# Third cross attention: row-wise softmax with on-chip transposes, V stationary for two heads, a head-by-head stream over written-out batches

### Which function is being tuned?

```python
xn = layer_norm(x, gamma_x, beta_x)            # context, 512 rows
ln = layer_norm(latents, gamma_l, beta_l)      # tokens, 256 rows
q = (ln @ Wq).reshape(b, m, h, d)
k_x, v_x = split(xn @ Wkv);  k_l, v_l = split(ln @ Wkv)
k = concat([rope_rotate_k(k_x), k_l]);  v = concat([v_x, v_l])
sim = jnp.einsum('bhid,bhjd->bhij', q * d ** -0.5, k)
attn = jax.nn.softmax(sim, axis=-1)
out = jnp.einsum('bhij,bhjd->bhid', attn, v)
return out.reshape(b, m, INNER) @ Wo
```

### Which lines change?

Every score is computed once, in rows, from both float16 halves of the query (two products of 768 columns for each head and half of the rows). VectorE takes the maximum, ScalarE computes Exp with the negated maximum as bias and accumulates the row's sum, GpSimd raises the sum to the power -1 and multiplies the 128x768 tile by it, TensorE transposes the tile block by block into one PSUM bank, and ScalarE copies it out, 512 columns at a time. V is now the weight operand, 64 columns of it, and two heads write to the two halves of one PSUM bank; the result already has the layout for the projection. `l_KH`, the column of ones, the DMA of the maxima, the transposes of the output and VectorE's division are gone. The float16 high halves of the keys are written by ScalarE, and the second copy of the queries by GpSimd, in place of VectorE. Scores run two heads ahead of the transposes, across batches too. The preparation of the next batch is spread over the heads, and its PSUM banks are 6 and 7 alone. All engines' batches are written out, without a hardware loop.

```diff
-        V2 = sb("l2_V", [P, 2, KB2, H2, HD2 + 1], at=l2)
+        V2 = sb("l2_V", [P, 2, KB2, H2, HD2], at=l2)
+        NP2 = 4
+        P2 = sb("l2_P", [P, NP2, QT, NK2], at=l2)
+        PT2 = sb("l2_PT", [P, NP2, KB2, SQ], at=l2)
...
+            def divide(b, h):                                     # GpSimd
+                s = h % NP2
+                pool.wait_ge(S["l2_E"], b * TILES2 + QT * (h + 1))
+                pool.tensor_tensor(rs2[:, s, :], sum2[:, s, :], mone[:], ALU.pow).then_inc(S["l2_rs"], 1)
+                pool.wait_ge(S["l2_rs"], b * H2 + h + 1)
+                pool.nop(nofuse=True)
+                for j in range(QT):
+                    ins = pool.tensor_scalar(P2[:, s, j, :], P2[:, s, j, :], rs2[:, s, j:j + 1], None, ALU.mult)
+                ins.then_inc(S["l2_Pn"], 1)
...
+            def maximum(b, h, j):                                 # VectorE
+                dve.wait_ge(S["l2_S"], b * TILES2 + QT * h + j + 1)
+                s = h % NP2
+                dve.tensor_reduce(nm2[:, s, j:j + 1], s_tile(j), AX.X, ALU.max, negate=True).then_inc(S["l2_max"], 1)
+            def turn(own, b, u, first=False, prepare=True, norm=True):
+                for h in range(H2):
+                    score = prepare or h + AHEAD < H2
+                    if h == 3 and not first:
+                        add(b - 1)
+                    if score:
+                        maximum(b, h + AHEAD, 0)
+                    if h == 0 and norm:
+                        moments(own, b + 2)
+                    if h == 1 and prepare:
+                        query_lows(b + 2, 1 - u)
+                    if h == 2 and prepare:
+                        latent_key_lows(b + 2, 1 - u)
+                    if 4 <= h and prepare:
+                        key_lows(b + 2, 1 - u, h - 4)
+                    if h == 7 and norm:
+                        first_norm(own, b + 2, b + 3)
+                    if score:
+                        maximum(b, h + AHEAD, 1)
+                    if 3 <= h < 7 and prepare:
+                        rotate(b + 2, h - 3)
+                    if h == 7 and norm:
+                        second_norm(b + 3)
...
+            def exponential(b, h, j):                             # ScalarE
+                act.wait_ge(S["l2_max"], b * TILES2 + QT * h + j + 1)
+                s = h % NP2
+                act.activation(P2[:, s, j, :], s_tile(j), ACT.Exp, bias=nm2[:, s, j:j + 1],
+                               accum_out=sum2[:, s, j:j + 1]).then_inc(S["l2_E"], 1)
+            def transposed(b, h, k, first=False):
+                if k == 0 and h % 2 == 0 and not (first and h < 4):
+                    act.wait_ge(S["l2_AV"], b * NC2 + h // 2 - 1)
+                n = h * (KB2 // 2) + k
+                act.wait_ge(S["l2_T"], b * GROUPS2 + n + 1)
+                act.activation(PT2[:, h % NP2, 2 * k:2 * k + 2, :], bk(0).rearrange("p (k q) -> p k q", q=SQ),
+                               ACT.Copy).then_inc(S["l2_PT"], 1)
...
+                    transposed(b, h, 0, first)
+                    if 4 <= h and prepare:
+                        key_highs(b + 2, 1 - u, h - 4)
+                    if score:
+                        exponential(b, h + AHEAD, 0)
+                    if h == 0 and prepare:
+                        tokens(b + 2)
+                    if h == 7 and prepare:
+                        values(b + 2, 1 - u, range(0, 2))
+                    transposed(b, h, 1)
+                    if score:
+                        exponential(b, h + AHEAD, 1)
+                    if h == 7 and prepare:
+                        values(b + 2, 1 - u, range(2, 4))
+                    transposed(b, h, 2)
...
+            def scores(b, u, h, j, first=False):                  # TensorE
...
+                for q, start in ((QHH, True), (QLM, False)):
+                    for cut in (slice(0, 512), slice(512, NK2)):
+                        ins = pe.matmul(s[:, cut], q[:, u, h, j * P:(j + 1) * P], KHL[:, u, h, cut], start=start, stop=not start)
+                ins.then_inc(S["l2_S"], 1)
+            def transposes(b, h, k, first=False):
...
+                if not (first and n == 0):
+                    pe.wait_ge(S["l2_PT"], b * GROUPS2 + n)
+                for a in range(2):
+                    for j in range(QT):
+                        ins = pe.transpose(bk(0)[:, a * SQ + j * P:a * SQ + (j + 1) * P],
+                                           P2[:, h % NP2, j, (2 * k + a) * P:(2 * k + a + 1) * P], ident[:])
+                ins.then_inc(S["l2_T"], 1)
+            def attend(b, u, c, t, first=False):
...
+                for r in range(2):
+                    ins = pe.matmul(bk(1)[HALF[r], 0:SQ], V2[:, u, t, 2 * c + r, :], PT2[:, (2 * c + r) % NP2, t, :],
+                                    start=(t == 0), stop=(t == KB2 - 1))
...
+                for h in range(H2):
+                    ahead(h, 0)
+                    transposes(b, h, 0, first)
+                    values_of_pair(h, 0)
+                    if prepare:
+                        if h == 0:
+                            flip(b + 2)
+                        elif 3 <= h < 7:
+                            keys(b + 2, h - 3, first)
+                        elif h == 7:
+                            values(b + 2, range(0, 2))
+                    ahead(h, 1)
+                    transposes(b, h, 1)
+                    values_of_pair(h, 1)
+                    if h == 0 and prepare:
+                        queries(b + 2)
+                    if h == 1 and prepare:
+                        latent_keys(b + 2)
+                    if h == 2 and not first:
+                        if prepare:
+                            pe.wait_ge(S["l2_Kl"], b + 2)
+                        project(b - 1)
+                    if h == 7 and prepare:
+                        values(b + 2, range(2, 4))
+                    transposes(b, h, 2)
+                    values_of_pair(h, 2)
+                if prepare:
+                    values(b + 2, range(4, KB2))
```

More of the change, by code:

```diff
@@ L1574, in build @@
[L1574 to L1579, removed]
+        NP2 = 4
+        P2 = sb("l2_P", [P, NP2, QT, NK2], at=l2)
+        PT2 = sb("l2_PT", [P, NP2, KB2, SQ], at=l2)
+        nm2 = sb("l2_nm", [P, NP2, QT], at=l2)
+        sum2 = sb("l2_sum", [P, NP2, QT], at=l2)
+        rs2 = sb("l2_rs", [P, NP2, QT], at=l2)
@@ L1586, in norms, with second_norm, copy_queries @@
                 rsqrt(pool, rstd[:, 0:QT + KT], ve[:, 0:QT + KT]).then_inc(S["rstd"], 1)
+            def second_norm(turn):
                 pool.wait_ge(S["l2_ve2"], turn)
                 rsqrt(pool, rstd[:, 6:8], ve[:, 6:8]).then_inc(S["l2_rstd2"], 1)
[L1590 to L1599, removed]
+            def copy_queries(turn, u):
+                pool.wait_ge(S["l2_Q"], turn)
@@ L1600, in copy_keys @@
                 pool.nop(nofuse=True)
                 for r in range(2):
-                    heads(r, slice(r, H2, 2), slice(SK, NK2), 0)
-                for c in range(NC2):
-                    pool.wait_ge(S["l2_K"], NC2 * (turn - 1) + c + 1)
+                    pool.tensor_copy(QHH[HALF[1 - r], u, r::2, :], QHH[HALF[r], u, r::2, :]).then_inc(S["l2_h"], 1)
+                    pool.wait_ge(S["l2_h"], 2 * (turn - 1) + r + 1)
                     pool.nop(nofuse=True)
-                    for r in range(2):
-                        heads(r, 2 * c + r, slice(0, SK), 2 + 2 * c)
@@ L1609, in l2_gpsimd @@
[L1609 to L1626, removed]
+            def divide(b, h):
[7 more added lines that the diff above has]
+                ins.then_inc(S["l2_Pn"], 1)
@@ new lines, in l2_gpsimd @@
+            pool.memset(mone[:], -1.0).then_inc(S["l2_init"], 1)
+            first_norm(1)
+            second_norm(1)
+            first_norm(2)
+            pool.wait_ge(S["rstd"], 4 * B + 2)
+            copy_queries(1, 0)
+            pool.wait_ge(S["l2_init"], 1)
+            divide(0, 0)
+            second_norm(2)
+            divide(0, 1)
+            turn(0, 0)
+            for b in range(1, B - 2):
+                turn(b, b % 2)
+            turn(B - 2, 0, norm=False)
+            turn(B - 1, 1, prepare=False, norm=False)
@@ L1633, in moments, with first_norm, second_norm, query_lows @@
                 stats(dve, own, xtiles(batch) + contexts(batch)).then_inc(S["ve"], 1)
-            def norms(own, batch, turn):
-                ctiles = contexts(batch)
+            def first_norm(own, batch, turn):
                 dve.wait_ge(S["rstd"], 4 * B + turn)
-                normalise(dve, ctiles, cn, at=QT).then_inc(S["l2_cn"], 1)
+                if not (isinstance(turn, int) and turn == 1):
+                    dve.wait_ge(S["l2_lt"], turn - 1)
+                normalise(dve, contexts(batch), cn, at=QT).then_inc(S["l2_cn"], 1)
                 own.step(dve, normalise(dve, xtiles(batch), xn))
-                tiles = [xn[:, j, :] for j in range(QT)]
-                stats(dve, own, tiles, at=6).then_inc(S["l2_ve2"], 1)
```

(183 more changed lines are left out.)

212 lines of the change are left out of this document (60 added, 152 removed).

### Where does the old version spend its time?

One profiled execution on the slowest core, in us unless ns is written; L12 is line 12 of the kernel. 1 busy time (PEld: TensorE's weight loads), 2 busy tenths in 40 slices (PEclk: granted clock), 3 DMA queues, 4 the chain that ended last, 5 costly groups with the idle time before them and its releaser, 6 DMA issues.

```text
span 1649.1 us, 23595 instructions
## 1 busy us (share of the span) xinstructions
PE 1261.1 (76%) x7703; PEld 826.1 (50%) x7707; DVE 1121.4 (68%) x2355; ACT 789.2 (48%) x1291; POOL 244.5 (15%) x237
## 2 busy tenths in 40 slices
PE   2578887885445379999997589979979999867670
PEld 1244454553224334444443247767668678746550
DVE  5887778763878766666666886867857866144557
ACT  1156655564222159999996123433433433334330
POOL 3611111100011200000001012101201011010630
PEclk9999999998557569999998779999999999977895
DMA  6000000000000023343331000000000000000200
GB/s 193 1 1 1 2 1 0 0 1 1 0 0 0 10 93 132 145 146 126 148 137 43 0 1 1 1 2 1 1 2 1 1 1 1 1 0 0 77 25 26
DMA packets 29250, 54.55 MB, mean 33 GB/s; under 512 B 3597, under 2 KB 21306, under 8 KB 25082
## 3 DMA queue, kind: packets, MB, share of 16 engines
q1 hardware_dynamic: 29178, 53.56, 9.5%
HBM read 52.21 MB, written 1.31 MB: 32 GB/s over the span
## 4 chain that ended last, share of the span: by engine, by line
PE 57%; DVE 21%; issue 11%; POOL 5%; ACT 4%; DVEq 0%; SPq 0%; DMA 0%; POOLq 0%; ACTq 0%
PE psum L1922 10%; PE psum L1461 7%; PE psum L1448 3%; PE psum L1450 3%; PE psum L1449 3%; DVE l_QA L544 3%; PE psum L1903 3%; PE psum L861 2%; PE psum L1904 2%; PE psum L1870 2%; POOL rstd L376 2%; PE psum L1883 2%; PE psum L1860 2%; PE psum L1859 2%; PE psum L1842 1%
## 5 line engine op out<-in xcount | busy, mean ns | idle before, releaser
L376 POOL TENSOR_TENSOR rstd<-ve,mhalf 128x2 f32<-128x2 f32 (+3 forms) x52 | 50.2, 965 | 1146.0 <-DVE ve L367 1146.0
L1807 ACT ACTIVATE l_PT<-psum 128x512 f32<-128x512 f32 x192 | 112.4, 596 | 190.1 <-PE psum L1904 189.6
L544 DVE TENSOR_REDUCE l_QA<-psum 128x1 f16<-128x512 f32 x256 | 167.4, 687 | 40.6 <-PE psum L787 40.1
L1922 PEld LDWEIGHTS psum<-l_V,l_PT 128*128 128x128 f32 x1536 | 182.4, 192 | 17.1 <-issue 10.0
L1922 PE MATMUL psum<-l_V,l_PT 128*128 128x65 f32 x1536 | 184.2, 271 | 0.0
L666 ACT ACTIVATE l_PT<-psum 128x1024 f32<-128x1024 f32 x128 | 130.8, 1029 | 65.2 <-PE psum L845 64.2
L1685 DVE TENSOR_REDUCE l_nm<-psum 128x1 f32<-128x768 f32 x128 | 118.4, 953 | 47.2 <-PE psum L1884 45.0
L1538 DVE SCALAR_TENSOR_TENSOR e_a<-e_v,e_cg 128x512 f32<-128x512 f32 x128 | 88.6, 693 | 85.5 <-ACT e_v L1504 85.4
L787 PE MATMUL psum<-l_KT,l_QT 128*128 128x512 f16 x256 | 100.9, 397 | 47.6 <-DVE l_QA L544 42.0
L1461 PE MATMUL psum<-e_a,e_wT 128*128 128x512 f32 x258 | 131.6, 592 | 0.0
L1903 PE MATMUL psum<-l_QHH,l_KHL 128*128 128x256 f16 x384 | 95.1, 277 | 17.6 <-ACT l_PT L1807 14.9
(11 more groups left out here) (389 smaller groups left out, 2486.7 us busy)
## 6 DMA issues: line engine op xcount, KB each, us to landing
e_C<-comb_rows SPq DMA_DIRECT2D x32, 1024.0 KB, 4.6
e_wn<-in_L_ffn_w SPq DMA_DIRECT2D x33, 128.0 KB, 2.1
l_m<-in_mask_Bx1xSxS_if SPq DMA_DIRECT2D x8, 512.0 KB, 3.3
e_wn<-in_L_ffn_w SPq DMA_DIRECT2D x33, 64.0 KB, 1.8
padb<-in_mask_BxS_ik SPq DMA_DIRECT2D x1, 1024.0 KB
out<-X SPq DMA_DIRECT2D x2, 512.0 KB, 3.2
X<-in_x SPq DMA_DIRECT2D x1, 896.0 KB, 11.3
Wkv<-in_L_xattn_Wkv SPq DMA_DIRECT2D x1, 512.0 KB
```

The costliest lines, as they stand in the source:

```text
L544: dve.tensor_reduce(QA[:, u, n % QT, n // QT, NEGMAX:NEGMAX + 1], bk(4 + n % 2), AX.X, ALU.max, negate=True).then_inc(S["l0_max"], 1)
L1807: act.activation(PT2[:, h % 2, 2 * k:2 * k + 2, :], bk(n % 2).rearrange("p (k q) -> p k q", q=SQ), ACT.Exp).then_inc(S["l2_P"], 1)
L1922: ins = pe.matmul(bk(2 + c % 2)[:, at:at + HD2 + 1], PT2[:, h % 2, t, j * P:(j + 1) * P], V2[:, u, t, h, :], start=(t == 0), stop=(t == KB ...
```

### How fast was the old version?

| | |
|---|---|
| median of the timed runs | 1653.82 us |
| the profiled execution | 1650.85 us, span 1649.1 us, mean granted TensorE clock 0.890 |
| PE busy over the span | 1261.1 us (76%) |
| DVE | 1121.4 us (68%) |
| ACT | 789.2 us (48%) |
| POOL | 244.5 us (15%) |
| share of PE in the chain that ended last | 57% |

### What happened to the run time?

The kernel now needs 0.57% less time.

The changed kernel takes 1646.19 us (median of 7 runs, 1643.77 to 1648.13) against 1653.82 us: ratio 0.9943, 95% interval 0.9926 to 0.996. It is faster by 7.6 us, where 51 us were forecast, and lies just above the range. The profiled execution took 1644.76 us, span 1642.9 us, mean granted clock 0.899.

What follows compares the result with a forecast made beforehand. TensorE was taken to set the stage's pace. Batches falling from about 62 to 57 us save 35 us over seven, the start 15 to 20 us: about 50 us saved, giving 1603 us, range 1565 to 1645.

Steps and rivals of the forecast that it cites:

- the range: Whole kernel: 1565 to 1645 us around a predicted 1603 us.
- TensorE's own work in a batch: Attention stage, each batch: TensorE's work goes from about 56 to about 50 us.
- V and transposes: TensorE, each batch: V product halves from about 21 to about 10 us; 96 added transposes cost 11 us.
- the stated danger: V product: column halves do not overlap, V stays 21 us, bank waits add; batch 66 us, kernel about 1668 us.
- The step that failed on the waits: Each batch: some 6 us lost around maxima, their transpose and DMA goes; new waits at the transpose bank come.
- the granted clock: Stage with many short pauses: a lower granted clock, as the 0.71 at its start, would push towards slower; no size given.
- The step on GpSimd: GpSimd's load in the stage rises to about 30 us.
- The start: Before the first head: four of 16 maxima remain and two large memsets go, saving 15 to 20 us.
- ScalarE's and VectorE's loads: Attention stage: ScalarE rises to some 43 us, VectorE falls to about 40 us.

Runs made afterwards that it cites:

- run 32: Not a follow-up run: "run" is a verb here; the heads of the first attention issue 32 such 64-column records in a row.

### Why was the prediction wrong?

**What the 7.6 us are made of.** The change is a gain from dropping the hardware loops and from a shorter start, and a loss from the new dataflow. With the loops of the old kernel written out and nothing else changed, it takes 1636.3 us, 16.7 us less than the runs beside it; the full change takes 1646.2 us, so the new dataflow as a whole is 10 us slower than the old one without its loops. By the traces, one execution each: the first head begins 16 us sooner, the loops' returns give 12 us, and the way from the first head to the end, 489.7 us where the old one has 479.2 with those 12 in it, takes 22 us back: 6 us in the stage. (Written out, the old stage is 12.3 us shorter in its trace, that of a run of 1641.3 us; where the other 4 of the 16.7 us arose is open.) The Trainium skill, in "Runtime: NRT & Kernel Launch", section "Instruction fetch mechanics", says that a taken branch outside the fetched window stalls until its page is there; the trace agrees, with 3.2 and 2.6 us at each return, and with two instruction packets of 16 KB fetched 3.1 us apart there.

**The main cause: TensorE's own work in a batch did not fall.** The prediction had 56 us going to 50; it is 56 us in both kernels. Before: the V product 192 records at 0.108 us, 20.7 us; the transposed scores 10.5; the coarse ones 5.2: 36.4 us. After: V, 24 groups of 0.58 us = 13.9 us; the new transposes, 24 groups of 0.53 us = 12.7; the scores 16 x 0.65 = 10.4: 37.0 us. The rest is the same but for about 1 us of maxima and output transposes. What was bought at V was paid at the transposes.

**The step that was mis-sized on TensorE: V and transposes.** They were put at 10 and 11 us and are 13.9 and 12.7. The two heads' products do overlap (their records start 0.007 us apart), so the stated danger did not come; but the array goes from 128-column to 64-column weights and back 24 times a batch, and each time costs 0.24 us. With one 128-column product in place of the two, the transposes ahead take 0.44 us and the V group 0.43; with twelve of the 64-column records in a row, they take 1.45 us and not 3 x 0.58 us. The heads of the first attention, from which the overlap was taken, run 32 such records in a row. "TensorEngine Tiling (Array Packing)", "Key Properties", in the Trainium skill, says that a change of tiling mode drains TensorE; the trace agrees, with this 0.24 us.

**The step that failed on the waits.** The prediction took 6 us of waiting a batch in the old kernel, read from one batch's end, as the price of the maxima and their DMA. Such a wait fell only where the loop returned, twice; the other batches lose about 5 us in all, 0.8 of it to a lower granted clock. So "the 6 us go" was true of 12 us in the whole kernel. In the new kernel 8 us a batch are lost, 6.6 to waits and 1.4 to the clock, where 7 were taken. With 6 us more of work and 1 us more of this, the batch, put at 57 us, is 64.

**The term that the sum did not have: the granted clock.** It was named as a risk, without a price. In four of five new batches the clock was 0.68 (a mix of 2.4 and 1.2 GHz) in the 5.4 us behind TensorE's pause of 2.15 us at the batch's end, and the batch took 64.4 us; in the fifth it stayed at 1.0, and the batch took 62.7 us. So a fall costs 1.7 us. It is no speciality of the new kernel: two of the four old batches that cross no loop's end took 62.2 instead of 60.5 us, with a mean granted clock of 0.97 instead of 1.00. What decides whether it comes is open: with the one 128-column product the pause was 3.0 us and the clock stayed full.

**The step on GpSimd.** It was put at about 30 us a batch and is 46. The 30 us leave about 1.0 us for each of the 16 tiles (beside the 9 us of before and eight powers of 0.72 us), and multiplying a 128x768 tile takes 2.29 us. That is no small side matter: with the multiplications all but left out the kernel takes 1623.3 us, and with a multiply and an add of 0.0, 0.91 us each and the same result, 1626.0 us, 20 us less than the change as made. GpSimd is not full, and TensorE waits for it nowhere in the five batches. But while it multiplies, VectorE's difference of the keys' halves takes 0.98 us on average instead of 0.69 (the first of each pair 0.68 us, the second 1.20 to 1.30), and the normalisation is longer too. These stand in line ahead of the maximum, the Exp and the value copies that TensorE waits for at a batch's end; this chain is read from the trace and not tested link by link. Of the 3.0 us a batch that the short multiplications gave, 1.7 came out of TensorE's waits and 1.3 out of the clock, which then stayed full. "SBUF — State Buffer", "Who interferes with whom", in the Trainium skill, says that a VectorE instruction with two SBUF inputs contends with GpSimd's reads; the trace agrees, as 0.98 us fell back to 0.69 with the short multiplications, which no longer ran at the same time.

**How far these steps explain the gap.** The parts of the sum are no measure of what their repair gives. Removing the switch alone gives 12.6 us, not the 47 that 5.9 us in eight batches would be: behind TensorE's work stands the round trip of the single transpose bank (transposes, ScalarE's copy, the next transposes), whose wait grew from 3.0 to 26.4 us in 360 us of the stage. With ScalarE's copy cut short as well, which also takes about 10 us a batch of work off ScalarE, the kernel took 1611.0 us, 22.6 us less. With nothing left out, but V in one run per head, that round trip lay bare and the kernel took 1668.6 us. Leaving out the multiplications alone gives 22.9 us, more than the switch. With switch and multiplications both gone it takes 1612.7 us, 34 of the 43 us between forecast and result. Of the other 9 us, the clock is a part: in that kernel three of five batches took 60.6 us with a lower clock and two 58.9 us without, about 1 us a batch. The remainder, the end-of-batch chain among it, I have not split. A second bank for the transposes was not tried, as the other banks are in use.

**What was right.** The start: 15 to 20 us were forecast for a shorter run-in, 16 us came. ScalarE's and VectorE's loads: 43 and 40 us a batch were forecast, 42.7 and 40.5 came. The kernel is faster, as forecast, but through this start and the loops, which the prediction did not mention, and not through its batches; that the direction came out right is in this part luck.

### What carries over to other kernels?

When a change swaps one form of a product for another, sum TensorE's start-to-start distances for all that comes in, transposes and mode changes included, before counting a gain. Read a wait at several batches before calling it the price of each batch; a wait at every second one points at the loop. Where a rewrite also removes a hardware loop, time the old code without its loop first: here that alone was worth twice the whole change. Where an operation on GpSimd is new, measure it in the very form that will be used: one more operand in the same instruction was worth 20 us here. And compare batches at the same granted clock, as its fall behind a pause was worth 1.7 us of a batch.

### What did the runs show of the hardware that was not expected?

- A GpSimd `tensor_scalar` with a multiply alone took 2.29 us on 128x768 float32, with a multiply and an add of 0.0 it took 0.91 us. While the long form ran, the second of two VectorE `tensor_tensor` on 64x512 with both inputs in SBUF took 1.20 to 1.30 us, the first 0.68 us; with the short form, which was over before them, both took 0.69 us.
- Going from 128-column to 64-column weights and back costs TensorE 0.24 us beside the products (0.09 us on entry, 0.15 us on leaving), at the full granted clock.
- A hardware loop's return cost TensorE 5.9 us (3.2 and 2.6 us a few instructions apart) in a body of two batches. The waits were gone when the loops of all five engines were written out.
- Behind a pause of 2.15 us the granted clock was 0.68 over the next 5.4 us in four batches and 1.00 in a fifth with the same work, and it stayed at 1.00 behind pauses of 3.0 us in another kernel; a batch with the fall was 1.7 us longer.
